# Four chained graph layers on one core: finished states kept as tables and gathered, in place of sums that each stage turns into states again

## The diff under test

The second convolution now adds its sum to the target's state, stores the complete state x1d, and also normalises it and stores the table h1. The scores stage gathers h1 and adds h1_off, which the first convolution makes for sources that have no sum; it normalises nothing. In the same way the weighted stage loads x1d and stores the complete state x2, and the first convolution stores x2_off; the first relational stage gathers x2 in place of a sum, loads the target's state as it is, and still normalises. Scores and second relational stage have two m_ps tiles. The store of xs and those of x1s, x1d (scores) and x2d fall away; x1d is now stored by the second convolution. The diff is cut to its core.

```diff
 def convolution(first):
-                            sp.dma_start(edge_cols(rows(xs), c), g[c.k][:, :, 0:D]).then_inc(x_out[c.k], 16)
...
                     def late(c):
+                        if first:
+                            sp.dma_start(edge_cols(rows(x2_off), c), kept[c.k][:, :, :])...
+                            sp.dma_start(edge_cols(rows(h1_off), c), h_next[c.k][:, :, :])...
+                        else:
+                                fetch(at(c.half + 1, c.k))
+                            sp.dma_start(edge_cols(rows(h1), c), h_next[c.k][:, :, :])...
+                    def fetch(c):
+                        sp.dma_start(target[c.k][:, :, :], edge_cols(rows(xd), c)).then_inc(xd_in[c.k], 16)
...
                     def product(c):                                    # ScalarE
+                        if first:
+                            for t in range(T):
+                                last = nc.scalar.activation(kept[c.k][:, t, :], o_ps[c.k][:, t * D:(t + 1) * D],
+                                                            ACT.Copy, scale=off[c.k][:, t:t + 1])
...
                     def turn_rows(c):                                  # TensorE
+                        if first:
+                            nc.tensor.matmul(o_ps[c.k]..., ident[:, :], g[c.k][:, :, 0:D], start=True, stop=False)
+                            last = add_row(o_ps[c.k][:, :], ADD_INACTIVE_X2)
...
                     # VectorE
+                    def next_apply(c):
+                        ready(dve, urooted, c)
+                        st.link(dve.reciprocal(umean[c.k][:, :], usd[c.k][:, :]))
+                        st.link(dve.scalar_tensor_tensor(h_next[c.k][:, :, :], u[c.k][:, :, :], 0.0,
+                                                         bc(umean[c.k][:, :], T), ALU.max, ALU.mult))
+                    def next_variance(c):
+                        variance(dve, usq[c.k][:, :, :], uvar[c.k][:, :], usquared, usummed, c)
...
                     def back(c):
                         if first:
+                            dve.tensor_tensor(u[c.k][:, :, :], x[c.k][:, :, :], rb(CENTRED_B2, T), ALU.add)...
...
                     def finish(c):                                     # second convolution
+                            ready(dve, xd_in, c, 16)
+                            st.link(dve.tensor_tensor(y[c.k][:, :, :], y[c.k][:, :, :], target[c.k][:, :, :], ALU.add))
+                            centre_apart(dve, st, y[c.k][:, :, :], u[c.k][:, :, :], umean[c.k][:, :], T, ucentred, c)

 def layer1_scores():
-                m_ps = ps("a1_m_ps", [P, T * D], ctx)
+                m_ps = [ps(f"a1_m_ps{k}", [P, T * D], ctx) for k in range(2)]
...
-                        ready_prev(pe, m_ready, c)
-                        relation_products(pe, m_ps, by_rel[c.k], 0).then_inc(m_made[c.k], 1)
+                        free(pe, m_ready, c)
+                        relation_products(pe, m_ps[c.k], by_rel[c.k], 0).then_inc(m_made[c.k], 1)
...
                     def front(c):
-                        st.mark(dve.tensor_tensor(source, g[c.k][:, :, :], x0[c.k][:, 0:T, :], ALU.add))
+                        st.mark(dve.tensor_tensor(hs[c.k][:, :, 0, :], g[c.k][:, :, :], x0[c.k][:, :, :], ALU.add))
                         st.link(dve.tensor_tensor(tl[:, :, :], sums[c.k][:, :, :], bc(cur[c.k][:, LAST, :], T), ALU.mult))
                         broadcast_back(dve, st, b, tl, cur[c.k], c)
-                        st.link(dve.tensor_tensor(target, b[c.k][:, :, :], x0[c.k][:, T:2 * T, :], ALU.add))
-                        centre_apart(dve, st, x[c.k][:, :, :], xc[c.k][:, :, :], mean[c.k][:, :], 2 * T, centred, c)
...
                     def back(c):
-                        variance(dve, sq[c.k][:, :, :], var[c.k][:, :], squared, summed, c)
-                        ready(dve, rooted, c)
-                        st.link(dve.reciprocal(mean[c.k][:, :], sd[c.k][:, :]))
-                        st.mark(dve.scalar_tensor_tensor(hs[c.k][:, :, 0, :], xc[c.k][:, 0:T, :], 0.0, ...))
-                        st.link(dve.scalar_tensor_tensor(hd[c.k][:, :, :], xc[c.k][:, T:2 * T, :], 0.0, ...))
+                        pass

 def weighted():
-                            nc.scalar.activation(relued[c.k][:, :, :], y[c.k][:, :, :], ACT.Relu)...
+                        sp.dma_start(base[c.k][:, :, :], edge_cols(rows(x1d), c)).then_inc(base_in[c.k], 16)
...
+                        st.link(dve.scalar_tensor_tensor(full[c.k][:, :, :], v, 0.0, base[c.k][:, :, :],
+                                                         ALU.max, ALU.add))

 def relational(first):
-                m_ps = ps(tag + "_m_ps", [P, T * D], ctx)
+                m_ps = [ps(f"{tag}_m_ps{k}", [P, T * D], ctx) for k in range(1 if first else 2)] * (2 if first else 1)
...
-                        sp.dma_start(x0[c.k][:, T:2 * T, :], edge_cols(rows(target_in), c)).then_inc(x_in[c.k], 16)
-                        sp.dma_start(sums[c.k][:, :, :], edge_cols(rows(target_sums), c)).then_inc(x_in[c.k], 16)
+                        if first:
+                            sp.dma_start(x[c.k][:, T:2 * T, :], edge_cols(rows(x2), c)).then_inc(x_in[c.k], 16)
...
-                        ready_prev(pe, m_ready, c)
-                        relation_products(pe, m_ps, by_rel[c.k], which).then_inc(m_made[c.k], 1)
+                        if first:
+                            ready_prev(pe, m_ready, c)
+                        else:
+                            free(pe, m_ready, c)
+                        relation_products(pe, m_ps[c.k], by_rel[c.k], which).then_inc(m_made[c.k], 1)
...
                     def front(c):
-                        st.link(dve.tensor_tensor(target, sums[c.k][:, :, :], x0[c.k][:, T:2 * T, :], ALU.add))
+                            st.mark(dve.tensor_tensor(x[c.k][:, T:2 * T, :], ...))   # second stage only
```

More of the change, by code:

```diff
@@ L38 @@
 (B1_L0, B2_L0, BQ, BIAS_L1, LN_G, LN_B, B1_L2, GAMMA, BETA, B2_L2, B_ATT, W_OUT,
- INACTIVE_L1, BN_SCALE, BN_SHIFT, INACTIVE_X2, INACTIVE_OUT) = range(17)
-ADD_B_ATT, ADD_INACTIVE = range(2)
+ INACTIVE_L1, BN_SCALE, BN_SHIFT, INACTIVE_X2, INACTIVE_OUT, CENTRED_B2) = range(18)
+ADD_B_ATT, ADD_INACTIVE, ADD_INACTIVE_X2 = range(3)
 class Chunk:
@@ L252, in rows @@
         return t[0:EP, :].rearrange("(p t) d -> p t d", p=P)
[L254 to L257, removed]
+    sum0a, h1, raw1, x2, sum2a, sum2b = [
+        table(n) for n in ("sum0a", "h1", "raw1", "x2", "sum2a", "sum2b")]
+    xd, h1_off, x2_off, x1d, msg, x2s, zs, zd, z3s, z3d, x3d = [
+        dram(n, (EP, D)) for n in ("xd", "h1_off", "x2_off", "x1d", "msg", "x2s", "zs", "zd", "z3s", "z3d", "x3d")]
     top = ExitStack()
@@ L290, in build @@
         ident = sb("ident", [P, P])
[L291 removed]
+        row = sb("row", [P, 18, D])
         wblock = sb("wblock", [P, 5, P])
@@ L531, in _ @@
                                  marks[:, 1:2]).then_inc(padded, 16)
-                    for t in (sum0a, raw1, sum2a):
+                    for t in (sum0a, h1, raw1, x2, sum2a):
                         sp.dma_start(t[EP:EP + 1, :], zero[:, :]).then_inc(stored, 16)
@@ L1210, in convolution @@
             tag = "ca" if first else "cb"
-            result = rows(sum0a if first else sum0b)
+            result = rows(sum0a if first else x1d)
             with ctx:
@@ L1230, in convolution @@
                 m_ps = [ps(f"{tag}_m_ps{k}", [P, T * D], ctx) for k in range(2)]
-                if not first:
+                u = two("u", [P, T, D])
+                usq = two("usq", [P, T, D])
+                h_next = two("h_next", [P, T, D])
+                umean = two("umean", [P, T])
+                uvar = two("uvar", [P, T])
+                usd = two("usd", [P, T])
+                (ucentred, usquared, usummed, urooted, u_ready, u_out) = [sems(f"{tag}_{n}", ctx) for n in (
+                    "ucentred", "usquared", "usummed", "urooted", "u_ready", "u_out")]
+                if first:
+                    off = two("off", [P, T])
+                    kept = two("kept", [P, T, D])
+                    o_ps = [ps(f"{tag}_o_ps{k}", [P, T * D], ctx) for k in range(2)]
+                    o_made, off_ready, kept_ready, kept_out = [sems(f"{tag}_{n}", ctx) for n in (
+                        "o_made", "off_ready", "kept_ready", "kept_out")]
+                else:
+                    target = two("target", [P, T, D])
+                    xd_in = sems(tag + "_xd_in", ctx)
                     nx = two("nx", [P, TN * D])
@@ L1250, in early @@
                     def early(c):
-                        if first:
-                            ready(sp, split, c)
-                            sp.dma_start(edge_cols(rows(xs), c), g[c.k][:, :, 0:D]).then_inc(x_out[c.k], 16)
-                        else:
+                        if not first:
+                            if isinstance(c.half, int) and c.half == 0:
+                                fetch(c)
                             free(sp, n_made, c)
```

(118 more changed lines are left out.)

244 lines of the change are left out of this document (100 added, 144 removed).

## What the kernel has to compute

```
h = relu(layernorm(x)); x = x + layer(h, edges)             # four times
layer 0: two GCN convolutions   out[dst] += (h @ W)[src] * dinv[src] * dinv[dst];  + b
layer 1: per-relation messages  h[src] @ W_r[type], attention from q = h[dst] @ Wq and keys of
         h[src], softmax over the edges of a target;  out = relu(layernorm(sum + bias) * g + b)
layer 2: two relational convolutions, mean per (target, relation), + h @ root, batch norm between
layer 3: additive attention  tanh([h_src, h_dst] @ W_attn.T + b) @ w_out, softmax, sum of h[src]
```

## The kernel as it stood

| | |
|---|---|
| median of 3 runs | 6583.12 us (6562.23 to 6587.65) |
| profiled execution | 6637.32 us, span 6635.6 us |
| PE busy | 3950.4 us (60%) |
| DVE busy | 4703.5 us (71%) |
| ACT busy | 1893.7 us (29%) |
| POOL busy | 3187.9 us (48%) |
| DMA | 784.56 MB, mean 118 GB/s |

### Its profile

One profiled execution on the slowest core, in us unless ns is written; L12 is line 12 of the kernel. 1 busy time (PEld: TensorE's weight loads), 2 busy tenths in 40 slices (PEclk: granted clock), 3 DMA queues, 4 the chain that ended last, 5 costly groups with the idle time before them and its releaser, 6 DMA issues. The chain is left out here.

```text
span 6635.6 us, 81539 instructions
## 1 busy us (share of the span) xinstructions
PE 3950.4 (60%) x20302; PEld 3266.6 (49%) x20302; DVE 4703.5 (71%) x9740; ACT 1893.7 (29%) x3738; POOL 3187.9 (48%) x3169
## 2 busy tenths in 40 slices
PE   6425532235765888886000888886888885454543
PEld 3212222222333888886000666665888885444442
DVE  9868856554555888886887788884555555888886
ACT  0013321111111333332333333332222222444443
POOL 7424457767773443340000444433334433777776
PEclk8756665556565677676555788996556656666665
DMA  2136643339895444441223777765778873444442
GB/s 54 32 101 185 188 110 78 79 66 132 135 138 101 107 107 102 101 102 42 73 86 85 138 157 150 151 150 121 189 178 206 196 187 91 109 107 108 109 108 71
DMA packets 569129, 784.56 MB, mean 118 GB/s; under 512 B 242049, under 2 KB 260949, under 8 KB 569046
## 3 DMA queue, kind: packets, MB, share of 16 engines
q1 hardware_dynamic: 463390, 682.90, 30.8%
q0 software_dynamic: 100960, 99.77, 20.9%
q10 hardware_dynamic: 4696, 1.07, 0.1%
HBM read 426.48 MB, written 361.09 MB: 119 GB/s over the span
## 5 line engine op out<-in xcount | busy, mean ns | idle before, releaser
L1795 PE MATMUL rb_m_ps<-wrel,rb_by_rel 128*128 128x64 f32 x3136 | 637.0, 402 | 102.0 <-ACT rb_m L2234 99.0
L1795 PEld LDWEIGHTS rb_m_ps<-wrel,rb_by_rel 128*128 128x128 f32 x3136 | 629.4, 313 | 113.1 <-issue 107.6
L811 POOL DMA_INDIRECT a_g<-sum0b,last_i x392 | 400.7, 1022 | 546.7 <-DVEq L1744 437.3
L811 POOL DMA_INDIRECT rb_g<-sum2a,last_i x392 | 390.8, 997 | 516.1 <-DVEq L2329 394.0
L811 POOL DMA_INDIRECT ra_g<-act,last_i x392 | 376.3, 960 | 439.8 <-DVEq L2329 329.9
L1795 PE MATMUL a_m_ps<-wrel,a_by_rel 128*128 128x64 f32 x3136 | 497.2, 338 | 0.0
L1795 PEld LDWEIGHTS a_m_ps<-wrel,a_by_rel 128*128 128x128 f32 x3136 | 491.6, 252 | 0.0
L811 POOL DMA_INDIRECT cb_g<-sum0a,last_i x392 | 408.4, 1042 | 158.2 <-issue 136.1
L822 POOL DMA_INDIRECT out<-a_y,out_i x392 | 412.7, 1053 | 137.1 <-issue 118.5
L811 POOL DMA_INDIRECT ca_g<-x_info,src_i x392 | 377.5, 963 | 159.8 <-issue 112.9
L811 POOL DMA_INDIRECT a_g<-sum2b,last_i x392 | 383.7, 979 | 119.5 <-issue 119.5
(11 more groups left out here) (592 smaller groups left out, 10834.0 us busy)
## 6 DMA issues: line engine op xcount, KB each, us to landing
x_info<-nf_x SPq DMA_DIRECT2D x48, 528.0 KB
z_nodes<-nf_z SPq DMA_DIRECT2D x49, 512.0 KB, 3.1
rb_nz<-z_nodes SPq DMA_DIRECT2D x49, 512.0 KB, 10.1
nf_x<-in_x SPq DMA_DIRECT2D x48, 512.0 KB
cb_nx<-in_x SPq DMA_DIRECT2D x48, 512.0 KB
x_kept<-cb_ny SPq DMA_DIRECT2D x48, 512.0 KB
rb_nx<-x_kept SPq DMA_DIRECT2D x48, 512.0 KB, 4.7
out<-rb_ny SPq DMA_DIRECT2D x48, 512.0 KB, 3.0
```

The source lines that it names most:

```text
L811: return pool.indirect_dma_start(out=tile, out_offset=None, in_=dram_t, in_offset=bass.IndirectOffsetOnAxis(ap=idx, axis=0))
L1795: last = nc.tensor.matmul(m_ps[:, t * D:(t + 1) * D], by_rel[:, rr, t * P:(t + 1) * P], wrel[:, which, rr, :], start=(rr == 0), stop=(rr = ...
```

## Expected

Each stage was taken to have its own limit, so the sum went stage by stage: -270 - 160 - 40 + 40 + 20 + 60 = -350 us, so 6230 us, range 6070 to 6400.

## On the chip

Change in run time: +1.2%.

The changed kernel takes 6661.09 us (median of 4 runs, 6642.5 to 6682.46) against 6585.39 us before (four runs; the median above is of three of them): ratio 1.012, interval 1.0074 to 1.0165. The ratios in this document are taken over all runs and need not be the quotient of two medians. The kernel became 1.2% slower; 6230 us had been forecast. The profiled execution took 6672.99 us, span 6671.3 us: TensorE busy 3701.0 us, VectorE 4719.6, ScalarE 1974.2, GpSimd 3187.8, DMA 771.74 MB at 116 GB/s.

The account below looks back on a forecast made before the run.

Parts of the forecast that it names:

- The step that failed: Second convolution: 3.6 us more on VectorE, 53% busy, plus a 256 KB load and store with DMA 90% busy; 60 us more.
- The strongest way to the other side: Scores stay at half clock, DMA holds second relational stage, second convolution 140 us more: near 6650 us; chance of slower 0.04.
- Scores, 270 us less: Scores: VectorE sheds about 6 of 17 us a chunk, TensorE's gaps shrink, clock rises; 14 us a chunk, 270 us less.
- Second relational stage, 160 us less: Second relational stage: second accumulator removes a 99.0 us wait, some clock returns, DMA stops it at 16 to 17 us a chunk.
- The small terms: First convolution 20 us more, weighted stage 40 us more, first relational stage 40 us less, all from VectorE work added or removed.

## Looking back

### Why the prediction was wrong

The change was forecast to save 350 us and cost 76 us (6585.39 to 6661.09).

**The step that failed: the second convolution "gains some 3.6 us on VectorE, which is only 53% busy", with a load and a store of 256 KB a chunk, for 60 us more.** It measured 409 us more (560 to 970 us over 48 chunks), and this is the main cause of the outcome. VectorE's added work was as sized (busy 289 us before and 464 after, 3.6 us a chunk), but it was counted as time that fits into a half idle engine; its waits were not placed in the engines' orders. The new square of a chunk two back stands in ScalarE's order behind the current chunk's messages and node rows, and VectorE's next part begins with a wait for it. VectorE waited 428.9 us on that square alone, the chunk went from 11.7 to 20.2 us, and with no engine over half busy the DMA share was 0.37. With the square and its root alone moved to the head of ScalarE's part, nothing else changed, the kernel took 6303.31 us, 358 us less. With them moved only ahead of the node rows it took 6397.97 us, which is the loop shortened by about 5 us a chunk: ScalarE's copy of the node rows and its wait ahead of that copy no longer stand before the square.

The Trainium skill, "TensorE: Matmul & The Clock Gate", section "Architectural detail: the array is 16× 32×32, not 1× 128×128", says of these engines' queues: "ACT/DVE are strict FIFO". The trace agrees: in one chunk of the kernel after, ScalarE's square starts at 2018.21 us, right behind its copy of the node rows, although its operand had been complete since 2007.22 us.

**What the added traffic and passes cost besides is near the 60 us forecast.** In the kernel with the square first, the same load, store and passes made the stage 48 us longer than before (608 against 560). VectorE still waited 53.1 us for the square in it, and ScalarE, which makes it, 151.3 us for stores of node rows; so what the traffic and what the passes cost by themselves was not measured.

**The strongest way to the other side came near the measured time by luck.** It ended near 6650 us, from scores that gain nothing, a second relational stage held by DMA, and a second convolution starved of DMA (140 us more). None of the three happened: the scores gained 262 us, the second relational stage 223, and of the 409 us lost in the second convolution about 360 came back with the square's place alone, all its DMA traffic kept.

**Scores, 270 us less: 262 measured, by the mechanism forecast.** The forecast was that VectorE sheds its layer norm passes (about 6 us a chunk), TensorE's gaps shrink and its clock rises. VectorE's busy time fell by 260 us (781 to 522, 5.4 us a chunk). TensorE's idle time fell from 132 to 22 us, and its busy time from 811 to 658 us, as the mean granted clock over the stage rose from 0.70 to 0.86. With one accumulator in place of two the stage took 679 us, with two 680, so the second accumulator had no part in it. That the clock rose because the gaps closed is what the forecast said; the two came together here and were not tried apart.

**Second relational stage, 160 us less: 223 measured.** The forecast was that the second accumulator takes TensorE's wait away and brings some clock back, up to a floor set by DMA. The wait of TensorE behind the one accumulator was 99.0 us. With the second taken away again the stage took 918 us, with it 689, so 228 us come from it. Only 32 us of these are idle time of TensorE, since new waits of 68.5 us for VectorE stand ahead of its products; 197 us are its busy time, 816 us with one accumulator and 619 with two. The mean granted clock over the stage was 0.61 with one and 0.76 with two, and a product took 401 and 333 ns in the mean. The term was too small because DMA was put as a floor at 16 to 17 us a chunk, from a share of 0.83 at 200 GB/s (from the measured 19.0 us a chunk before, that floor allows 97 to 145 us, less than the 160 of the sum). The stage then ran at 14.4 us a chunk, and at 256 GB/s in the stretch shown.

The Trainium skill, "TensorE: Matmul & The Clock Gate", section "HAM oscillation — how this bites in real kernels", describes a kernel whose array falls back to 1.2 GHz in every step of its loop, at a DMA wait of some 3 to 5 us. The trace of the kernel with one accumulator agrees that a wait in every step and the lower level go together, with a shorter wait: there 64 products took 13.8 us at a granted clock of 0.50 (1.2 GHz) behind an idle time of 2.25 us, and in the kernel with two 7.36 us at 1.00 (2.4 GHz) behind 0.15 us. That the length of the wait decides it is not shown (below).

**The small terms.** The first convolution cost 66 us in place of 20, the weighted stage 76 in place of 40, the first relational stage gave 17 in place of 40. The first two were again counted as busy time; why the first relational stage gave so little stays open. In the weighted stage VectorE has a new wait of 40.7 us for the store of the complete state two chunks back, beside the 34 us of its new pass (49 x 0.69). In the first convolution VectorE waits 68.2 us for ScalarE's eight scaled copies before it can write their factors again, and GpSimd 52.6 us for a TensorE product that now reads the gathered rows; that these two waits make the 46 us missed was not tried alone.

Put together: in the kernel with the square first the stages stand against before at +66 us (first convolution), +48 (second), -267 (scores), +76 (weighted), -24 (first relational) and -222 (second relational), in sum -323; its span is 336 us below that of before, its median 285 us (6303.31 against 6588.36, where the profiled execution of before was 49 us above the median). That is near the -350 us forecast, in part because misses cancel: the three small terms came out 98 us worse than forecast, and the second relational stage 62 us better.

### What to carry to other kernels

A pass added to an idle engine is not priced by its duration. Write down where its waits stand in every engine's fixed order, and follow the loop that they close: a wait for a result two chunks old costs nothing only if nothing of the current chunk stands ahead of it on the engine that makes it. When all engines and the DMA become less busy while the stage gets longer, look for the one wait that VectorE or TensorE has in every chunk, and try to move the instruction that it waits for before anything is taken out. A second accumulator pays where the profile shows the products waiting for the copy of those before (99.0 us in the second relational stage, worth 228 us in all, most of it by the clock); in the scores, where they never waited, it was worth nothing, though TensorE was 97% busy there.

### What was not expected of the hardware

The DMA share is no measure of what is left. It was 0.90 at 131 GB/s in the second convolution before, 0.92 at 168 GB/s with the square first, 0.97 at 256 GB/s in the second relational stage after. The difference lies in the software queue, that of the gathers. The queues of the stretch 1700 to 1900 us in the second convolution, of the kernel before and then of the kernel after, and last those of the second relational stage of the kernel after, 5000 to 5200 us (packets, MB, share of 16 engines):

```profile
q0 software_dynamic: 4447, 4.57, 61.7%
q1 hardware_dynamic: 7124, 21.68, 28.2%
```

```profile
q1 hardware_dynamic: 6863, 17.47, 25.0%
q0 software_dynamic: 2560, 2.63, 12.1%
```

```profile
q1 hardware_dynamic: 20135, 47.68, 65.2%
q0 software_dynamic: 3516, 3.61, 31.6%
```

For the same 1 KB, one gather packet took 0.617 x 16 x 200 / 4447 = 0.44 us in the first, 0.121 x 16 x 200 / 2560 = 0.15 us in the second and 0.316 x 16 x 200 / 3516 = 0.29 us in the third, and all of it counts as busy. The longest packets stood in the stretch with 131 GB/s, not in the one with 256, so the rate alone does not set their time; what does stays open. The Trainium skill, "Perfetto Trace Analysis", section "Identifying the Most-Contended Engine", says that with 16 engines occupancy is misleading for DMA and points to the use of HBM instead; the stretches here agree, with shares of 0.90 to 0.97 at 131 to 256 GB/s.

TensorE's clock needs no long idle time to stay low. In the second relational stage before, a gap of about 2 us a chunk went with a mean granted clock of 0.61 while TensorE was 89% busy; but one chunk of the kernel before ran its 64 products in 7.33 us right behind a gap of 2.24 us (its order of time):

```profile
5028.60 7.33 PE L1795 MATMUL rb_m_ps<-wrel,rb_by_rel 128*128 128x64 f32 x64 [2.24 <-ACT rb_m L2234]
```

And in the kernel after the same stage has 27 waits of up to 5.1 us ahead of its products, with TensorE 90% busy, and a mean clock of 0.76:

```profile
PE rb_m_ps L1875 <- DVEq L2384: 65.5, 27, 5.1
```

So the gap alone does not decide it, and what else does stays open.
